# Routing logits with a one-column stationary operand instead of a broadcast one

**Trace summary.** One profiled execution on the slowest core, in us unless ns is written; L12 is line 12 of the kernel. 1 busy time (PEld: TensorE's weight loads), 2 busy tenths in 40 slices (PEclk: granted clock), 3 DMA queues, 4 the chain that ended last, 5 costly groups with the idle time before them and its releaser, 6 DMA issues.

```text
span 159.5 us, 4000 instructions
## 1 busy us (share of the span) xinstructions
PE 143.7 (90%) x1188; PEld 104.0 (65%) x1188; DVE 112.7 (71%) x366; ACT 102.5 (64%) x262; POOL 107.5 (67%) x190
## 2 busy tenths in 40 slices
PE   7763967898789999999999999999999999979993
PEld 5442544565447777777777777777777876768882
DVE  6578758999968787878787878777777764532211
ACT  3423399997777767878777777777747467354440
POOL 8228994888899978888868686868383855376110
PEclk9996599999999999999999999999999999999999
DMA  5997334521626171717171718162717155053431
GB/s 153 301 293 229 136 132 148 195 72 39 210 72 225 12 274 29 261 27 258 39 251 31 251 30 258 34 231 51 255 29 253 41 164 162 26 181 118 142 136 37
DMA packets 20229, 23.07 MB, mean 145 GB/s; under 512 B 3952, under 2 KB 15600, under 8 KB 20208
## 3 DMA queue, kind: packets, MB, share of 16 engines
q1 hardware_dynamic: 18352, 21.93, 43.5%
q10 hardware_dynamic: 1856, 0.88, 2.0%
HBM read 12.58 MB, written 2.10 MB: 92 GB/s over the span
## 4 chain that ended last, share of the span: by engine, by line
PE 65%; DVE 12%; POOL 9%; issue 6%; ACT 4%; DMA 2%; SPq 0%; ACTq 0%; POOLq 0%; DVEq 0%
PE bank_q L737 18%; PE bank_e L698 8%; PE bank_g L628 8%; PE bank_f L698 6%; DVE negmax L826 4%; PE bank_a L671 4%; PE bank_a L617 3%; PE bank_e L724 3%; POOL xn L374 3%; PE bank_a L660 3%; PE bank_g L660 3%; DMA ctx_sb<-in_ctx_t 2%; PE bank_f L677 2%; POOL heads_n L405 2%; PE bank_e L581 2%
## 5 line engine op out<-in xcount | busy, mean ns | idle before, releaser
L737 PE MATMUL bank_q<-ew,hid_t 128*128 128x128 f32 x256 | 34.7, 280 | 0.5 <-ACT hid_t L526 0.5
L737 PEld LDWEIGHTS bank_q<-ew,hid_t 128*128 128x128 f32 x256 | 30.9, 192 | 1.2 <-issue 1.2
L374 POOL TENSOR_SCALAR xn<-x,mv,rstd 128x128 f32<-128x128 f32 x32 | 25.3, 798 | 1.7
L414 POOL TENSOR_TENSOR x_b<-x,ew 128x256 f32<-128x256 f32 x16 | 11.7, 730 | 21.6 <-DMA ew<-in_experts 17.8
L526 ACT ACTIVATE hid_t<-bank_e,ew 128x256 f32<-128x256 f32 x32 | 13.5, 480 | 9.8 <-PE bank_e L698 9.8
L405 POOL TENSOR_TENSOR heads_n<-heads_t,inv_sum 128x256 f32<-128x256 f32 x16 | 10.1, 631 | 12.6 <-DVE inv_sum L898 12.6
L698 PE MATMUL bank_e<-xn_t,ew 128*128 128x256 f32 x64 | 17.7, 399 | 0.0
L847 DVE TENSOR_TENSOR x<-bank_a,x_bo 128x256 f32<-128x256 f32 x16 | 6.7, 421 | 14.8 <-PE bank_a L671 14.8
L628 PE MATMUL bank_g<-probs_t,v_all 128*32 128x256 f32 x256 | 17.1, 385 | 0.0
L698 PE MATMUL bank_f<-xn_t,ew 128*128 128x256 f32 x64 | 16.6, 381 | 0.1
L891 DVE STREAM_TRANSPOSE heads_t<-bank_g 128x512 f32<-128x512 f32 x16 | 11.4, 715 | 3.8 <-PE bank_g L628 3.1
(11 more groups left out here) (86 smaller groups left out, 377.9 us busy)
## 6 DMA issues: line engine op xcount, KB each, us to landing
q_stack<-q_parts SPq DMA_DIRECT2D x48, 128.0 KB, 2.6
ew<-in_experts SPq DMA_DIRECT2D x16, 320.0 KB, 3.3
ew<-in_experts SPq DMA_DIRECT2D x16, 258.0 KB, 2.7
out_y<-y_sb SPq DMA_DIRECT2D x16, 128.0 KB, 3.3
x_sb<-in_x SPq DMA_DIRECT2D x2, 768.0 KB, 6.6
k_stack<-k_parts SPq DMA_DIRECT2D x6, 128.0 KB, 2.5
k_stack<-k_parts SPq DMA_DIRECT2D x3, 256.0 KB, 3.0
cst<-in_consts ACTq DMA_DIRECT2D x1, 260.0 KB, 4.0
```

Source lines behind the costliest of these rows:

```text
L374: nc.gpsimd.tensor_scalar(xn2[:, par, q, :], x1[:, n % NX, q, :], mv2[:, par, q, 0:1], rstd2[:, par, q, :], ALU.subtract, ALU.mult).then_i ...
L414: nc.gpsimd.tensor_tensor(x1_b2[:, n % 2], x1[:, n % NX], b2_of(n).unsqueeze(1).to_broadcast([P, QT, D]), ALU.add).then_inc(x1b2_done, 1)
L737: mm = nc.tensor.matmul(bank_q[:, 0, q * P:(q + 1) * P], hid_t[:, n % 2, c, q * P:(q + 1) * P], w2_of(n, c), start=(c == 0 and q == 0), st ...
```

**Old kernel.**

| what | value |
|---|---|
| device time, median of 3 (lowest, highest) | 161.26 us (160.51, 161.46) |
| profiled execution: its own time | 161.26 us |
| profiled execution: span | 159.5 us |
| mean granted TensorE clock | 0.979 |
| PE busy | 143.7 us, 90% |
| PEld (weight loads) busy | 104.0 us, 65% |
| DVE busy | 112.7 us, 71% |
| POOL busy | 107.5 us, 67% |
| ACT busy | 102.5 us, 64% |

**Task.**

```python
def reference(x, ctx, ...):                      # x (16,256,128), ctx (16,64,128)
    x = x + xattn(layernorm(x), ctx)             # 16 heads of 8, softmax, output projection
    h = layernorm(x)
    scores = einsum('bh,he->be', h.mean(axis=1), Wr) + br     # Wr (128,8): the logits
    e = argmax(scores, axis=-1)                  # one expert per batch element
    return x + relu(h @ W1[e] + b1[e]) @ W2[e] + b2[e]        # W1 (8,128,512), W2 (8,512,128)
```

**Change tried.** The stationary operand of the logits product is the single column of `tok_sum` instead of that column broadcast to 128 columns, and the output is partition 0 of `bank_g` instead of all 128.

```diff
-                nc.tensor.matmul(bank_g[:, 0, 0:NE], tok_sum[:, n % NX:n % NX + 1].to_broadcast([P, P]), const("wr"),
+                nc.tensor.matmul(bank_g[0:1, 0, 0:NE], tok_sum[:, n % NX:n % NX + 1], const("wr"),
                                  start=True, stop=True).then_inc(logit_done, 1)
```

**After the run.** Change in run time: +0.62%.

| what | before | after |
|---|---|---|
| device time, median of 11 runs (lowest, highest) | 161.23 us (160.51, 161.67) | 162.2 us (161.6, 162.62) |
| ratio to before, 95% interval | | 1.0062 [1.0041, 1.0084] |
| profiled execution: its own time | 161.26 us | 161.8 us |
| profiled execution: span | 159.5 us | 160.0 us |
| PE busy | 143.7 us | 144.9 us |

What follows compares the result with a forecast made beforehand. TensorE was taken to bound the kernel where the change acts; 0.05 to 0.09 us gained per step over 16 steps gives 0.8 to 1.4 us, so 1.1 off 161.26 us: predicted 160.2 us, range 159.2 to 161.2.

Steps and rivals of the forecast that it cites:

- Where TensorE bounds: Steady part: the same TensorE sequence repeats about every 8 us without a pause; ScalarE, VectorE and GpSimd are not bounding.
- What a load costs by its columns: Stationary operand loads: 0.84 ns per column, so 127 more columns would cost 107 ns.
- What the whole product took before: Logits product stretches the queue by 0.12 us and the down matmuls behind it grow from 0.89 to 0.99: 0.22 us per step.
- The first logits load hides under the transposes before it: Logits product: its first load is hidden by the transposes ahead, so only its exposed second load gets shorter.
- The size of the gain: Logits product's second load, exposed: shortening it gains 0.05 to 0.09 us per step, 0.8 to 1.4 us over 16 steps.
- a fixed cost of perhaps 30 ns: What is left of the shortened logits load: at most about 60 ns, perhaps 30.
- The slow side: A one-column load's own cost adds 0.11 us to each of 16 products: 163.0 us; slower by over 1% had 0.04.
- The fast side: Both exposed load slots vanish in each step: 158.2 us; faster by over 1% had 0.24.
- both slots of 0.11 us: Two exposed loads per step, about 0.11 us each: the logits product's second and the down product's first.

**Why the prediction was wrong.**

**The main cause.** The change made the kernel slower, 162.2 against 161.23 us (ratio 1.0062 [1.0041, 1.0084]), because the weight load of the one-column logits product no longer goes ahead under the transposes before it. It starts 0.42 us after their first load where it started at 0.22, behind a pause of 0.17 us: a loss of 0.20 us in each steady step. Shorter loads give back 0.10 us. The rest, 0.10 us, stretches the step from 8.011 to 8.108 us. What decides is whether the stationary operand has more than 64 columns: with the column broadcast to 64 columns the pause was there and the time 163.19 us (ratio 1.0125 [1.0067, 1.0182]); with 65 columns there was no pause and the time was 160.43 us (0.9936 [0.9903, 0.9969]). The reading that fits all runs is that TensorE's array then works in another shape than for the full products around it, and has to run out of the matmuls ahead before the shape changes. The traces show the pauses, not the array's shape itself.

**Where TensorE bounds (right in the steady part, too wide for the whole).** The prediction held that the steady part follows TensorE's sequence alone, so that a gain or loss there is a gain or loss in the end. It is so: over eight steps the trace after falls back by 0.77 us, evenly. But it counted 16 steps and held that VectorE and GpSimd don't bound. In the first of them they do (the chain of waits from 36 to 47 us runs over them), and only eleven steps became longer.

**What a load costs by its columns (right).** It took 0.84 ns a column from loads of 128 and 32 columns, 190 and 109 ns, which puts one column at about 83 ns; it was 81. The Trainium skill, "TensorE: Matmul & The Clock Gate", section LDWEIGHTS, has the number of columns over 1.2 in ns, 0.83 a column. The traces agree in that slope only: their durations hold some 80 ns on top of it.

**What the whole product took before (right).** The prediction read 0.22 us a step from the chain of waits. With the product moved elsewhere, the transposes and the query projection's load stood 1.11 us apart instead of 1.33, which is 0.22.

**"The first logits load hides under the transposes before it" (the step that failed).** This was read from the kernel before and carried over to the changed kernel as if only the length of the second load would change. With 1 column the first load doesn't hide: it starts 0.20 us later, and that stood in the sum as nothing. The prediction read the queue from the chain of matmuls, which shows no pause between products. The loads of the same trace had pauses of 0.33 and 0.41 us without a releaser, at changes between operands of 128x128, 64x128 and 128x32, and nothing in the range, which ended at 161.2 us where 162.2 was measured, stood for such a cost.

**The size of the gain (fits where no pause arises, not measured for one column).** The prediction put a shortening of one exposed load at 0.05 to 0.09 us a step. With 65 columns, where the load is 63 columns shorter, the step fell by 0.05 us, from 8.01 to 7.96, and the kernel by 0.6%. What one column without a pause would give was not measured. The upper end, 0.09, rested on a fixed cost of perhaps 30 ns that no row gave; the one-column product issued a second time cost about 25 ns for each load with its matmul.

**The slow side (near in size, wrong by its cause).** It was named as a cost of a one-column load of its own, one slot of 0.11 us in each of 16 products, 163.0 us. The measured loss was 0.10 us a step, and 162.2 us, as fewer steps count. That the size is so near is luck, as it is what is left of 0.20 lost and 0.10 gained. The product itself is cheap: issued twice in a row, the second cost 0.05 us a step (162.93 us in all). Moved behind the query projection, where the loads pause in any case, the same one-column product let the kernel take 160.66 us (0.9986 [0.9947, 1.0025]), with 0.20 us less in each step.

**The fast side (its figure doesn't follow from its words).** With both slots of 0.11 us gone in 16 steps, the time would be 161.26 - 16 x 0.22 = 157.7 us, and not the 158.2 that stood there without a working. Nothing measured came near either.

**What to carry to other kernels.**

Before a stationary operand is made narrower or its rows fewer, look at the shapes of the products ahead and behind in TensorE's timeline: where they are full, staying above 64 columns kept the loads going ahead here, and a narrower product started its load 0.2 us later, behind two transposes. If a product has to be narrow, put it where a pause at a change of shape stands already. The pause isn't the same everywhere: it was 0.17 us behind the transposes and 0.33 us behind the query projection. The 64-row loads that change the shape once more followed the one-column load there after only 0.13 us. Idle time of the weight loads marked "issue" at such places, in a stage that TensorE bounds, is a price to be counted, not an artefact.

**What the runs showed of the hardware.**

- Among these full float32 products, the limit lies between 64 and 65 columns, with as many output partitions: pause of 0.17 us with 64, none with 65, and 2.8 us of device time between the two.
- A transpose of a 32-column operand shows no such pause: in the timeline of the kernel before, its load goes out in the rhythm of the full ones around it, 0.11 us ahead of the next.

```profile
79.32 0.52 PEld L671 LDWEIGHTS bank_a<-cst,attn_t 128*128 128x128 f32 x4
...
79.76 0.10 PEld L686 LDWEIGHTS bank_q<-cst,negmax 128*32 128x32 f32 x1
...
79.87 0.73 PEld L698 LDWEIGHTS bank_f<-xn_t,ew 128*128 128x128 f32 x4
```

The number of columns alone thus doesn't decide whether a load waits. The Trainium skill, "TensorEngine Tiling (Array Packing)", section Tile-to-Partition Mapping under Restrictions, has column tiling shut out the transpose mode for float32 input. The missing pause would fit that, but no run here shows it to be the reason.
- Leaving the narrow shape is cheaper than entering it here. From the start of the one-column load to the first full load behind it is 0.12 us, of which a further one-column product costs 0.05, while entering costs 0.20.
